# The fp16 state of an LSTM over graph nodes: nodes in their own order, four graphs interleaved at each node

### What does this kernel compute?

```python
h = relu(einsum('ts,bsh->bth', adj, x @ Wg0 + bg0))
h = relu(einsum('ts,bsh->bth', adj, h @ Wg1 + bg1))
for p in range(1, 5):
    nw = 128 // p
    wins = h[:, :nw * p, :].reshape(128 * nw, p, 128)
    last = lstm_last(Wih[p - 1], Whh[p - 1], bih[p - 1], bhh[p - 1], wins)
    h = h.at[:, arange(nw) * p + (p - 1), :].set(last.reshape(128, nw, 128))
x = layernorm(x + h)
# then a second layer: mixing by the normalised adjacency, two linear
# layers with batch norms, a residual and a last layernorm
```

### Which lines change?

The state lies in the order half of the eight graphs, node, graph of four: the four graphs of a node are 8 contiguous bytes, and nodes follow in their own order. A window's node k is then one access pattern for every p, of 8-byte runs that lie 8 p bytes apart, and the two-piece product is gone. The ReLU after the second mixing reads its PSUM bank transposed (inner step of 512 bytes, four elements) and writes the new order; the first LSTM's results need no rearrangement. The transposition of the state in the back stage loads as weights the elements of one graph, which lie 8 bytes apart. The matmuls that run before the first data arrive are 24 of 200 columns of float32r zeros in place of 8 of 512 columns of fp16 zeros. The host no longer reorders the nodes.

```diff
 def columns_of(job):
-    return {1: BANK, 2: GB * (P // 2), 3: GB * 2 * RUN3, 4: GB * (P // 4)}[job[1]]
+    return BANK if job[1] == 1 else GB * (P // job[1])
...
-                ops.append(("PE", (job, "gate", gate), input_us(job, 3), [(prev, "low")]))
+                ops.append(("PE", (job, "gate", gate), matmul_us(n, 3), [(prev, "low")]))
...
-        h_hi = two("h_hi", [P, GB, P], F16)
-        h_lo = two("h_lo", [P, GB, P], F16)
+        h_hi = two("h_hi", [P, 2, P, 4], F16)
+        h_lo = two("h_lo", [P, 2, P, 4], F16)
...
+        zeros = sb("zeros", [P, 200], mybir.dt.float32r)
...
         def window(t, p, k):
 
-            if p == 2:
-                return [t[:, :, 64 * k:64 * k + 64]]
-            if p == 4:
-                at = 64 * (k % 2) + k // 2
-                return [t[:, :, at:at + 63:2]]
-            first, second = ((0, 65), (64, 2), (1, 66))[k]
-            if second < first:
-                return [t[:, :, at:at + 3 * RUN3 - 2:3] for at in (first, second)]
-            ap = t[:].ap
-            return [bass.AP(t, first, [list(ap[0]), [second - first, 2], [P, GB], [3, RUN3]])]
...
+            nw = P // p
+            return t[:, :, k:k + p * (nw - 1) + 1:p, :]
+
+        def by_node(t):
+
+            return t.rearrange("p (n w b) -> p n w b", n=2, b=4)
...
-            pe.wait_ge(sem_zeros, 1)
-            keep_warm(gate_bank[0][0], WARM_UP)
+            pe.wait_ge(sem_zeros, 2)
+            for _ in range(3 * WARM_UP):
+                mm(gate_bank[0][0][:, 0:200], zeros[:, 0:P], zeros[:], start=True, stop=True)
...
-                        mm(to, h_hi[h][:, 4 * n + b, :], ident16[:], start=True, stop=False)
-                        ins = mm(to, h_lo[h][:, 4 * n + b, :], ident16[:], start=False, stop=True)
+                        mm(to, h_hi[h][:, n, :, b], ident16[:], start=True, stop=False)
+                        ins = mm(to, h_lo[h][:, n, :, b], ident16[:], start=False, stop=True)
...
-                def input_parts(stop):
-                    input_pass(w_in[0], seen[0], True, False)
-                    input_pass(w_in[1], seen[0], False, False)
-                    return input_pass(w_in[0], seen[1], False, stop)
+                def high_part(dst, w, v, start):
+                    mm(dst, w[0], v[0], start=start, stop=False)
+                    mm(dst, w[1], v[0], start=False, stop=False)
...
-                    input_parts(False)
+                    high_part(to_input, w_in, seen, True)
+                    mm(to_input, w_in[0], seen[1], start=False, stop=False)
...
-                        ins = activation(h1T[:, n, :], front_to(g, h, n)[:], ACT.Relu)
+                        ins = activation(h1T[:, n, :].rearrange("p (t b) -> p t b", b=4),
+                                         front_to(g, h, n)[:].rearrange("p (b t) -> p t b", b=4), ACT.Relu)
...
+            ve.memset(zeros[:].bitcast(F32), 0.0).then_inc(sem_zeros, 1)
             ve.memset(s_hi[0][:], 0.0).then_inc(sem_zeros, 1)
...
                     if p == 1:
-                        hi, lo = (t[h][:, 4 * k:4 * k + 4, :] for t in (h_hi, h_lo))
-                        f = f.rearrange("p (b t) -> p b t", b=4)
+                        hi, lo = (t[h][:, k].rearrange("p t b -> p (t b)") for t in (h_hi, h_lo))
...
-                        [hi], [lo] = window(h_hi[h], p, k), window(h_lo[h], p, k)
-                        f = like(f, hi)
+                        hi, lo = window(h_hi[h], p, k), window(h_lo[h], p, k)
+                        f = by_node(f)
...
-    x = a["x"][:, NODE_ORDER]
-    adj = a["adj"][NODE_ORDER][:, NODE_ORDER]
+    x = a["x"]
...
-    rows = result.reshape(nb // GB, P, GB, P).transpose(0, 2, 1, 3).reshape(nb, P, P)
-    return rows[:, np.argsort(NODE_ORDER)]
+    return result.reshape(nb // GB, P, GB, P).transpose(0, 2, 1, 3).reshape(nb, P, P)
```

More of the change, by code:

```diff
@@ L30, in gates_of @@
     return GATES_FIRST if job[1] == 1 or job[2] == 0 else GATES_NEXT
-NODE_ORDER = [t for r in (0, 1) for t in range(r, P, 2)]
-RUN3 = P // 6
 def columns_of(job):
-    return {1: BANK, 2: GB * (P // 2), 3: GB * 2 * RUN3, 4: GB * (P // 4)}[job[1]]
-def pieces_of(job):
-    return 2 if job[1:] == (3, 1) else 1
+    return BANK if job[1] == 1 else GB * (P // job[1])
 def matmul_us(columns, passes):
@@ L54 @@
 WIDE_US = 2 * matmul_us(2 * BANK, 1)
-def input_us(job, passes):
-    return matmul_us(columns_of(job), passes) + (pieces_of(job) - 1) * passes * 0.012
 def vector_us(columns, rate=1):
@@ L120, in lstm_stage @@
             for gate in gates:
-                ops.append(("PE", (job, "gate", gate), input_us(job, 3), [(prev, "low")]))
+                ops.append(("PE", (job, "gate", gate), matmul_us(n, 3), [(prev, "low")]))
         else:
             for gate in "igf":
-                ops.append(("PE", (job, "input", gate), input_us(job, 3), [(prev, "act", bank_reader(prev, gate))]))
+                ops.append(("PE", (job, "input", gate), matmul_us(n, 3), [(prev, "act", bank_reader(prev, gate))]))
             for gate in "ig":
@@ L129, in lstm_stage @@
             ops.append(("PE", (job, "gate", "f"), matmul_us(n, 3), []))
-            ops.append(("PE", (job, "input", "o"), input_us(job, 3), [(job, "act", "i")]))
+            ops.append(("PE", (job, "input", "o"), matmul_us(n, 3), [(job, "act", "i")]))
             ops.append(("PE", (job, "gate", "o"), matmul_us(n, 3), []))
@@ L604, in window @@
         def window(t, p, k):
-            if p == 2:
-                return [t[:, :, 64 * k:64 * k + 64]]
-            if p == 4:
-                at = 64 * (k % 2) + k // 2
-                return [t[:, :, at:at + 63:2]]
-            first, second = ((0, 65), (64, 2), (1, 66))[k]
-            if second < first:
-                return [t[:, :, at:at + 3 * RUN3 - 2:3] for at in (first, second)]
-            ap = t[:].ap
-            return [bass.AP(t, first, [list(ap[0]), [second - first, 2], [P, GB], [3, RUN3]])]
-        def like(cols, view):
-            names, sizes = "hbs"[4 - len(view.shape):], view.shape[1:]
-            return cols.rearrange(f"p ({' '.join(names)}) -> p {' '.join(names)}", **dict(zip(names, sizes)))
+            nw = P // p
+            return t[:, :, k:k + p * (nw - 1) + 1:p, :]
+        def by_node(t):
+            return t.rearrange("p (n w b) -> p n w b", n=2, b=4)
         @block.tensor
@@ L742, in lstm_product @@
                 to = to[:, 0:n]
+                to_input = by_node(to)
                 rows_at = slice(GATE_AT[gate] * P, (GATE_AT[gate] + 1) * P)
@@ L775, in lstm_product @@
                             pe.wait_ge(sem_split, 1)
-                    signal(input_parts(True), op, h)
+                    high_part(to_input, w_in, seen, True)
+                    signal(mm(to_input, w_in[0], seen[1], start=False, stop=True), op, h)
                 elif what == "input":
@@ L785, in lstm_product @@
                         wait(pe, (prev, "high"), g, h)
-                    high_part(w_rec, state)
+                    high_part(to, w_rec, state, False)
                 else:
@@ L790, in lstm_product @@
                     if gate in "fo":
-                        high_part(w_rec, state)
-                    signal(mm(to, w_rec[0], state[1], start=False, stop=True, skip_group_check=shared), op, h)
+                        high_part(to, w_rec, state, False)
+                    signal(mm(to, w_rec[0], state[1], start=False, stop=True), op, h)
             run(pe, "PE", emit)
@@ L1170 @@
         "x": x.reshape(nb // GB, GB, P, P).transpose(0, 2, 1, 3).reshape(nb // GB, P, GB * P),
-        "adj": adj,
-        "adjT": adj.T,
+        "adj": a["adj"],
+        "adjT": a["adj"].T,
         "w0": a["L0_gnn_Wg0"],
```

### What did one profiled run look like?

How to read it: one execution, slowest core, us unless ns; L and a number is a source line. 1 busy time by engine, 2 the same in 40 slices (tenths; PEclk the granted TensorE clock), 3 DMA queues, 4 the chain that set the end, 5 groups by cost and what they waited for, 6 DMA issues and landing times.

```text
span 881.9 us, 15645 instructions
## 1 busy us (share of the span) xinstructions
PE 845.5 (96%) x5048; PEld 535.0 (61%) x5048; DVE 710.4 (81%) x1794; ACT 595.4 (68%) x1186; POOL 67.9 (8%) x58
## 2 busy tenths in 40 slices
PE   8999999999999999999999999999999988899984
PEld 5666667666666667666767675766665655333442
DVE  5577878887888879888987888888888977577995
ACT  4576666766676667766776767676767644792398
POOL 0000000000000000000000000000000000000575
PEclk9999999999999999999999999999999989999998
DMA  6000010012001100110010101010000001144145
GB/s 207 25 25 1 8 65 1 29 44 74 1 25 48 67 4 24 48 39 33 24 48 24 48 24 48 25 49 25 25 25 26 25 34 63 56 139 139 71 168 190
DMA packets 17692, 44.96 MB, mean 51 GB/s; under 512 B 2032, under 2 KB 3184, under 8 KB 17520
## 3 DMA queue, kind: packets, MB, share of 16 engines
q1 hardware_dynamic: 17648, 44.39, 14.1%
HBM read 27.61 MB, written 16.78 MB: 50 GB/s over the span
## 4 chain that ended last, share of the span: by engine, by line
PE 76%; issue 9%; DVE 8%; ACT 4%; DMA 1%; SPq 1%; POOL 0%; ACTq 0%; DVEq 0%; POOLq 0%
PE gate_bank L761 30%; PE gate_bank L737 9%; PE gate_bank L753 6%; PE gate_bank L754 5%; PE gate_bank L792 5%; PE front_bank L664 3%; PE back_bank L710 3%; PE front_bank L681 3%; PE front_bank L675 3%; DVE bn L974 3%; PE front_bank L669 3%; PE back_bank L718 1%; ACT z L893 1%; PE back_bank L720 1%; PE back_bank L719 1%
## 5 line engine op out<-in xcount | busy, mean ns | idle before, releaser
L761 PE MATMUL gate_bank<-h_hi,w_hi 128*128 128x256 f16 (+3 forms) x592 | 175.9, 315 | 5.9 <-DVE h_lo L1068 3.4
L844 ACT ACTIVATE gate_i<-gate_bank,lstm_bias 128x256 f32<-128x256 f32 (+2 forms) x176 | 99.9, 568 | 115.0 <-PE gate_bank L792 87.5
L761 PE MATMUL gate_bank<-h_hi,w_lo 128*128 128x256 f16 (+3 forms) x592 | 175.7, 314 | 0.0
L761 PE MATMUL gate_bank<-h_lo,w_hi 128*128 128x256 f16 (+3 forms) x592 | 175.5, 314 | 0.0
L844 ACT ACTIVATE gate_o<-gate_bank,lstm_bias 128x512 f32<-128x512 f32 (+2 forms) x176 | 99.6, 570 | 37.0 <-PE gate_bank L792 28.1
L753 PE MATMUL gate_bank<-s_hi,w_hi 128*128 128x256 f16 (+2 forms) x384 | 112.9, 302 | 0.8 <-DVE s_hi L1065 0.8
L1051 DVE SCALAR_TENSOR_TENSOR gate_f<-gate_o,gate_f 128x512 f32<-128x512 f32 (+2 forms) x176 | 94.0, 539 | 23.9 <-ACT gate_f L850 22.4
L754 PE MATMUL gate_bank<-s_hi,w_lo 128*128 128x256 f16 (+2 forms) x384 | 112.6, 302 | 0.0
L844 ACT ACTIVATE gate_g<-gate_bank,lstm_bias 128x256 f32<-128x256 f32 (+2 forms) x176 | 99.5, 566 | 7.7 <-PE gate_bank L737 3.7
L792 PE MATMUL gate_bank<-s_lo,w_hi 128*128 128x256 f16 (+2 forms) x384 | 100.3, 302 | 0.0
L850 ACT ACTIVATE gate_f<-cell 128x512 f32<-128x512 f32 (+2 forms) x176 | 87.9, 507 | 9.7 <-DVE cell L1042 5.5
(11 more groups left out here) (159 smaller groups left out, 1512.0 us busy)
## 6 DMA issues: line engine op xcount, KB each, us to landing
x_front<-in_x SPq DMA_DIRECT2D x16, 512.0 KB, 4.1
rows_sb<-in_x SPq DMA_DIRECT2D x16, 512.0 KB, 3.3
x_kept<-normed_sb SPq DMA_DIRECT2D x16, 512.0 KB, 2.7
z<-x_kept SPq DMA_DIRECT2D x16, 512.0 KB, 3.7
out<-z SPq DMA_DIRECT2D x15, 512.0 KB, 3.1
z<-in_wr SPq DMA_DIRECT2D x1, 1536.0 KB, 6.9
out<-z SPq DMA_DIRECT2D x2, 256.0 KB, 2.2
wih_sb<-in_wih SPq DMA_DIRECT2D x1, 192.0 KB, 2.6
```

The lines of the kernel that those rows point to most:

```text
L761: last = mm(like(to[:, at:at + size], view), w, view, start=start and j == 0, stop=stop and j + 1 == len(views), skip_group_check=shared)
L844: ins = activation(acts[gate][h][:, 0:n], gate_bank[h][bank_of(job, gate)][:, 0:n], ACT.Tanh if gate == "g" else ACT.Sigmoid, bias=lstm_bi ...
```

### What were the times without the change?

| | |
|---|---|
| time, median of 3 runs (lowest to highest) | 883.76 us (883.23 to 884.33) |
| the profiled execution: its time, and its span in the profile | 883.75 us, 881.9 us |
| PE (TensorE matmuls) busy | 845.5 us (96%), 5048 instructions |
| PEld (weight loads, overlapping PE) busy | 535.0 us (61%) |
| DVE (VectorE) busy | 710.4 us (81%) |
| ACT (ScalarE) busy | 595.4 us (68%) |
| POOL (GpSimd) busy | 67.9 us (8%) |
| chain that ended last, share of the span | PE 76%, issue 9%, DVE 8%, ACT 4% |

### Faster or slower?

Change in run time: -3.7%.

The kernel after the change takes 850.6 us (849.96 to 851.29) against 883.7 us before, a ratio of 0.9625 with a 95% interval of 0.9609 to 0.9642: 33 us less. TensorE is still the busiest engine and carries 75% of the chain that ended last, after 76% before; VectorE's share of the span rises because the span is shorter.

What follows compares the result with a forecast made beforehand. The prediction took TensorE, busy 99.18 of 100 us, to bound the LSTM stage: 39 us saved on reads, less 8 for weight loads and 1 at the start, about 30; 80%, 24 us, arrives, so about 859 us, range 845 to 876.

Steps and rivals of the forecast that it cites:

- a pass over 336 columns 6 bytes apart costs 77 ns more than over packed ones: TensorE's state reads for p = 3: 383 against 306 ns; with 35 ns per piece of 168, 39 us in all.
- every window goes at the packed rate: TensorE's state reads: 8-byte runs put four elements into 16 bytes, so no loss is expected and the 39 us go.
- The rival, that a read costs the bytes it spans: State reads: p = 3 gains nothing, 720 p = 4 passes double, 79 us, about 970 us; slower end given 0.10.
- the transposition's weight loads, 8 bytes apart: State transposition in the back stage: if loads double, 256 of them add up to 15 us; 8 us counted.
- the start loses 1 us: Kernel start: the ReLU's strided PSUM read and new warm-up have no row; 1 us counted.
- 80% of TensorE's relief reaches the end: Whole kernel: VectorE at 84% makes more waits, so 24 us of about 30 us arrive.
- the forecast relief of TensorE, 30 us: TensorE's time: 39 us of read surplus gone, less 8 us for weight loads and 1 us at the start.

### Why was the prediction right?

The kernel went from 883.7 to 850.6 us because TensorE's reads of the state for p = 3 no longer take every third fp16 element. With only these reads made packed in the kernel before, it took 847.1 us, 36 us less; with only the stride of three put back into the kernel after, it took 888.2 us, 37.6 us more. No other part that was tried moved the time by more than 8.4 us. The forecast of 859 us with a range of 845 to 876 had the direction and the mechanism; its terms were off as follows.

- That a pass over 336 columns 6 bytes apart costs 77 ns more than over packed ones, 39 us in all: confirmed. The matmul's mean fell from 383 to 309 ns, and the trace has 220 ns from start to start before, about 148 with the 8-byte runs and 142 packed. With 33 passes a part and 16 parts this is 38 us for the 8-byte runs and 41 for packed columns.
- That every window goes at the packed rate, because four elements come out of every 16 bytes: right within about 5%. The 8-byte runs cost 280 against 275 ns at 256 columns, 309 against 305 at 336 and 387 against 379 at 512, and as p = 2 and p = 4 had been at the packed rate, they lost a little. With all these reads packed the kernel took 842.2 us, so this term, counted as nothing, is about 8 us. The rival, that a read costs the bytes it spans, so that p = 3 gains nothing and p = 4 doubles, is refuted by the same rows. It also falls by 8-byte runs 64 bytes apart, which span 16 bytes a column and took 303 ns against 306 packed. Pairs 16 bytes apart took 476 ns, but they span 8 bytes a column, so the rival, too, has them at about this price.
- That the transposition's weight loads, 8 bytes apart, would cost 8 us: too high by all of it. They take 114 in place of 98 ns but are overlapped by matmuls, whose starts stayed 0.06 us apart.
- That the start loses 1 us: the first product starts 1.55 us later, at 6.63 in place of 5.08 us, behind the 24 matmuls of zeros. How much of this the whole kernel loses is not shown: the last of the four products of the first front stage began at 13.95 in place of 12.57 us, but in two other runs at 13.48 us with the old start (the kernel before with packed reads for p = 3) and at 13.44 us with the new one (the kernel after with all reads packed). The ReLU's transposed read of PSUM costs nothing, 597 against 596 ns.
- That 80% of TensorE's relief reaches the end, since VectorE at 84% busy would make more waits: too low, and not for that reason. Putting the stride back cost 37.6 us of a computed 38, and the packed reads alone brought 36 of 41, 88%. Of these 41 us the steady loop passes on 96%, 2.46 of 2.57 us a part, with VectorE at 88%; the shortfall lies mostly outside it, as in the last five parts, which got 7.5 us shorter in place of 12.3. VectorE still has slack at 87%, its share in the kernel after: with 0.35 us more of its work a part, by writing the new state of p = 3 to elements 6 bytes apart as before, a part grew by 0.11 us and the kernel took 852.0 us, 1.4 us more, which its interval does not tell from nothing. Of the last 11 us of relief, from packing every read, 76% arrived.

That the forecast relief of TensorE, 30 us, came out near what the terms make with their measured sizes is in part luck: the 8 us for the weight loads, which cost nothing, stand against the 8 us of the 8-byte runs, which the forecast counted as nothing. The 9 us by which the kernel was faster than forecast are mostly the 80%, which took off 6 us. The sum itself, 883.8 less 24, gives 860 us rather than 859.

A sum from the steady loop comes near: a part loses 33 times 72 ns for p = 3, 2.38 us, and gains 21 passes of 8 ns and 45 of 6 ns for p = 2 and p = 4, 0.44 us; 1.94 us are computed and 2.14 measured, of which VectorE's cheaper writes bring 0.11. Sixteen parts at 2.14 less the 1.55 us of the start make 32.7 us, and 33.1 were measured; this agreement is in part chance, because the last five parts take 178.81 in place of 186.24 us, 7.4 us less and not 10.7. The new order of the static list of work is not behind the gain: with the old list a part of the steady loop takes as long, and the kernel took 851.7 us, 1.1 us more.

One difference is explained only in part. The kernel before with packed reads for p = 3 took 847.1 us and the kernel after with all reads packed 842.2 us; the profiled executions differ by 5.4 us. In the steady loop the latter's part is 0.20 us shorter (four take 169.78 and 170.59 us), which makes 3.2 us over 16 parts, and the writes' 0.11 us is about half of it. Another 1.4 us lies at the end: from the fifteenth part to the sixteenth the granted clock of TensorE was 0.95 with all reads packed and 0.81 in the other, means of its two levels of 2.4 and 1.2 GHz, and this stretch and the last phase took 21.65 and 140.46 us against 22.47 and 141.02. In the stretch ahead of it TensorE was busy for 88 and 87% of the time. Why the clock differed, and the rest, stay open.

### What carries over to other kernels?

When matmuls follow each other without gaps, compare the mean of a strided pass with that of a packed pass of the same columns: the difference times the count is what a layout is worth, and in a stretch where TensorE is 99% busy nearly all of it arrives (here 2.46 of 2.57 us a part), even with the next engine at 88%. For fp16 columns, lay out the moving operand so that each 16 bytes that are touched give four columns; it need not be contiguous, so four batch elements can be interleaved innermost, and the 8-byte runs of this kernel, 16, 24 and 32 bytes apart, cost at most about 5% more than packed columns. Weight loads that became slower, 114 in place of 98 ns, cost nothing here, because matmuls overlapped them.

### What did the runs show of the hardware?

A moving fp16 operand of 336 columns took, as the mean of a matmul's record: 306 ns packed, 309 for pairs 8 bytes apart and for 8-byte runs 24 bytes apart, 303 for 8-byte runs 64 bytes apart, 388 for single elements 6 bytes apart, and 477 for single elements 8 bytes apart or pairs 16 bytes apart (476). From start to start these are about 142, 148, 143, 220 and 298 ns. So with four columns or fewer from each 16 bytes the price goes, within about 4%, by the number of 16-byte lines touched, counted again at each return (84 of them at 143 to 148 ns, 126 at 220 and 168 at 298), and neither by the bytes spanned nor by the length of a run; packed columns, eight to a line, gain nothing further. The Trainium skill, in "SBUF — State Buffer" (section "Door 1: The DMA port swizzle"), states 16-byte cachelines in SBUF, of which two hits absorb the access latency. The rows here fit lines of this size, but with two columns a line a pass took double, 298 against 142 ns from start to start; 2.67 a line took 220 ns, and the full rate came with four.

ScalarE read PSUM with an inner step of 512 bytes over four elements at the packed price, 597 against 596 ns.
